# Head rows turned into values, outputs loaded in two stages, and list 2's block loads split between two queues

### What does this kernel compute?

```python
# third feed-forward: gates from an attention over list 2 (16 = 4 heads x 4 experts)
h = (x_flat @ W_gat).reshape(M, HEADS, NUM_EXPERTS)
e = jax.nn.leaky_relu(a_src[src] + a_dst[dst], negative_slope=0.2)
e_max = jax.ops.segment_max(e, dst, num_segments=M)            # maxima of list 2
...
for ei in range(NUM_EXPERTS):                                  # 4 experts
    hh = jax.nn.gelu(x @ W1[ei] + b1[ei], approximate=False)
    out = out + g[..., None] * (hh @ W2[ei] + b2[ei])

# fourth graph layer, on the layer norm of x
h = (feat @ W.T).reshape(N, H, D)                              # 8 heads of 32
e = jnp.einsum('ehd,ehd->eh', h[src], h[dst]) * (1.0 / jnp.sqrt(jnp.float32(D)))
m = jax.ops.segment_max(e, dst, num_segments=N)
ex = jnp.exp(e - m[dst])
s = jax.ops.segment_sum(ex, dst, num_segments=N)
msg = h[src] * (ex / s[dst])[:, :, None]
out = jax.ops.segment_sum(msg, dst, num_segments=N)
```

### What was edited?

List 2's blocks: GpSimd loads the whole first block, and of every other block the second table's half, while SyncE loads the first table's half; the buffer in `XT` comes first. The wait for the stores of the outputs moves from SyncE, before the barrier, to ScalarE and to the load that needs them. The outputs' loads: only chunk 0 and the weights are issued in the gates' stage, chunks 1 to 4 and the first three masks in the norm's stage; those masks lie in `ROWS` now. Values: `Y256` is no longer a product of the normalized tiles with the weights; the head rows `HT` are transposed instead, a chunk later, and two tiles are copied at a time. ScalarE takes the next chunk's square root before it copies the head rows. `l2h_pool` runs on GpSimd after `pairs_pool`; semaphores that cross stages are added to a list (not shown).

```diff
@@ -1223,10 +1223,12 @@
                 spread(sp, f"l2e_stored{n % 4}", outs_rows(e)[:, 4 * c:4 * c + 4, :], O_ST[n % 4])
                 if c == NC - 1 and e + 2 < E_LATE:
                     load(e + 2)
-            for b in range(4):
-                sp.wait_ge(sem(f"l2e_stored{b}"), LOADED * E_LATE * NC // 4)
             sp.wait_ge(sem("l2e_rows_in"), 4 * LOADED)
             stage_end(sp)
+
+        def outs_stored(eng):
+            for b in range(4):
+                eng.wait_ge(sem(f"l2e_stored{b}"), LOADED * E_LATE * NC // 4)
 
         def early_pe(pe):
             H1, _ = hidden(M_LATE)
@@ -1295,14 +1297,19 @@
         def outs_ahead(sp):
             spread(sp, "outs_loaded_first", OUTS[0], outs_rows(0)[:, 0:T - 1, :])
 
+        def outs_chunk(sp, c):
+            for e in (1, 2, 3):
+                spread(sp, f"outs_loaded{c}", OUTS[e][:, 4 * c:4 * c + 4, :], outs_rows(e)[:, 4 * c:4 * c + 4, :])
+
         def outs_sp(sp, then):
 
             spread(sp, "outs_loaded_first", OUT_LAST, outs_rows(0)[:, T - 1, :])
-            for c in range(NC):
-                for e in (1, 2, 3):
-                    spread(sp, f"outs_loaded{c}", OUTS[e][:, 4 * c:4 * c + 4, :], outs_rows(e)[:, 4 * c:4 * c + 4, :])
-                if c == 1:
-                    ahead(sp, then)
+            outs_chunk(sp, 0)
+            ahead(sp, then)
+            stage_end(sp)
+            for c in range(1, NC):
+                outs_chunk(sp, c)
+            masks_ahead(sp)
             stage_end(sp)
 
         ECOL = sb("ECOL", [128, 4, 16])
@@ -1625,17 +1632,18 @@
         XT_FLAT = XT[:].rearrange("p b n -> p (b n)")
         BLOCKS = {1: [[flat(WORK, b * N, HT2, 2 * P)] for b in range(4)],
                   2: [[flat(v, at + c * N, HT2, 2 * P) for c in range(2)] for v, at in
-                      ((WORK, 0), (WORK, 2 * N), (XT_FLAT, 0))]}
+                      ((XT_FLAT, 0), (WORK, 0), (WORK, 2 * N))]}
 
         def unit_of(n):
 
             return n // 4 * 2 + n % 2, n // 2 % 2
 
-        def nbmax_load(sp, s, tables, m):
+        def nbmax_load(sp, s, tables, m, which=(0, 1), landed="_blocks"):
             bufs = BLOCKS[len(tables)]
             r, g = m // 2, m % 2
-            for table, to in zip(tables, bufs[m % len(bufs)]):
-                spread(sp, f"{s}_blocks{m % len(bufs)}", to,
+            for c in which[0:len(tables)]:
+                table, to = tables[c], bufs[m % len(bufs)][c]
+                spread(sp, f"{s}{landed}{m % len(bufs)}", to,
                        table[0:PAIRS, :].rearrange("(t p n) o -> p t (n o)", p=P, n=N)
                        [:, HT2 * g:HT2 * (g + 1), 2 * P * r:2 * P * (r + 1)])
 
@@ -1643,6 +1651,24 @@
 
             for m in range(len(BLOCKS[len(tables)])):
                 nbmax_load(sp, s, tables, m)
+
+        def l2h_sp(sp):
+
+            for m in range(1, T):
+                if m >= 3:
+                    sp.wait_ge(sem("l2h_turned"), 2 * (m - 3) + 2)
+                nbmax_load(sp, "l2h", pairs2, m, (0,))
+            stage_end(sp)
+
+        def l2h_pool(pool):
+
+            pool.wait_ge(sem("l2e_p"), E_LATE * NC * M_LATE)
+            nbmax_load(pool, "l2h", pairs2, 0, (0, 1), "_second")
+            pool.wait_ge(sem("l2h_open"), 1)
+            for m in range(1, T):
+                if m >= 3:
+                    pool.wait_ge(sem("l2h_turned"), 2 * (m - 3) + 2)
+                nbmax_load(pool, "l2h", pairs2, m, (1,), "_second")
 
         def nbmax_sp(sp, s, tables, kept):
             nb = len(BLOCKS[len(tables)])
@@ -1666,8 +1692,13 @@
             bufs = BLOCKS[n_tables]
             for n in range(UNITS_N):
                 m, b = n // 2, n % 2
-                if b == 0:
-                    pe.wait_ge(sem(f"{s}_blocks{m % len(bufs)}"), LOADED * n_tables * (m // len(bufs) + 1))
+                if b == 0 and n_tables == 1:
+                    pe.wait_ge(sem(f"{s}_blocks{m % len(bufs)}"), LOADED * (m // len(bufs) + 1))
+                elif b == 0:
+                    from_pool = 1 if m % len(bufs) == 0 else 0
+                    if m:
+                        pe.wait_ge(sem(f"{s}_blocks{m % len(bufs)}"), LOADED * (m // len(bufs) + 1 - from_pool))
+                    pe.wait_ge(sem(f"{s}_second{m % len(bufs)}"), LOADED * (m // len(bufs) + 1 + from_pool))
                 if n >= 2:
                     pe.wait_ge(sem(s + "_mask"), 2 * (n - 1))
                 for j in range(HT2):
@@ -1683,6 +1714,8 @@
             return heads * (n + 1) + 2 * (n // 4) + max(0, n % 4 - 1)
 
         def nbmax_act(act, s, heads, masks, kept):
+            if not kept:
+                outs_stored(act)
             for n in range(UNITS_N):
                 b = 3 * (n % 2)
                 act.wait_ge(sem(s + "_turned"), n + 1)
@@ -1934,6 +1967,7 @@
             l2j_row3(sp, 1)
             for n in range(3, NC * T):
                 if n == T:
+                    outs_stored(sp)
                     outs_ahead(sp)
                 if n >= T and n % T == 5 and n // T + 1 < NC:
                     sp.wait_ge(sem("l2j_added"), T * (n // T))
@@ -2138,11 +2172,13 @@
 
         H, DH = 8, 32
         G4 = H // 2
+        MASKS_AHEAD = 3
         HT = ROWS[:, 0:2, :]
         NEG_ROW = ROWS[:, 2, :].bitcast(BF16).rearrange("p (m n) -> p m n", m=2)
         ONES_B, NIDENT_B, IDENT_B = (ROWS[:, 3, 64 * q:64 * q + 64].bitcast(BF16) for q in range(3))
         ONES_32 = ROWS[0:P, 3, 192:192 + DH]
-        MASK_IN = [flat(WORK, u * (N // 2), N // 2).bitcast(BF16) for u in range(4)]
+        MASK_IN = [(flat(ROWS[:].rearrange("p a b -> p (a b)"), 8 * N - (u + 1) * (N // 2), N // 2) if u < MASKS_AHEAD
+                    else flat(WORK, 0, N // 2)).bitcast(BF16) for u in range(4)]
         MX3 = G
         NEGS = sb("NEGS", [P, 96 + T * H * 3], BF16)
         NEG = [NEGS[:, 96:].rearrange("p (t h q) -> p t h q", h=H, q=3)[:, :, :, q] for q in range(3)]
@@ -2155,7 +2191,7 @@
 
         NORM_IN = flat(WORK, T * D, 8, D)[0:P]
         TURNED = [flat(WORK, T * D + 8 * D + u * 2 * CH, 2, CH) for u in range(2)]
-        PROD_BANKS, H_BANKS = (4, 5), (6, 7)
+        VALUE_BANKS, H_BANKS = (4, 5), (6, 7)
 
         def l3_norm_dve(dve):
             st = Steps(dve, "l3g_steps")
@@ -2210,6 +2246,18 @@
             stage_end(dve)
 
         def l3_norm_pe(pe):
+            def values(c):
+
+                pe.wait_ge(sem("l3g_h"), 2 * c + 2)
+                for q in range(2):
+                    if c:
+                        pe.wait_ge(sem("l3g_out"), 2 * (c - 1) + q + 1)
+                    for t in (4 * c + 2 * q, 4 * c + 2 * q + 1):
+                        for m in range(2):
+                            at = t % 2 * D + m * 128
+                            ins = pe.transpose(PS[0:P, VALUE_BANKS[q], at:at + 128], HT[:, m, t * P:(t + 1) * P], IDENT[:])
+                    ins.then_inc(sem("l3g_prod"), 1)
+
             pe.wait_ge(sem("ahead_loaded"), 16 * 4)
             for c in range(NC):
                 for t in range(4 * c, 4 * c + 4):
@@ -2220,14 +2268,9 @@
                         ins = pe.transpose(PS[0:128, t % 4, b * P:b * P + P], NORM_IN[:, t % 8, b * 128:(b + 1) * 128],
                                            IDENT[0:P, 0:P])
                     ins.then_inc(sem("l3g_turned"), 1)
-                for t in range(4 * c, 4 * c + 4):
-                    pe.wait_ge(sem("l3g_kept"), t + 1)
-                    if t >= 2:
-                        pe.wait_ge(sem("l3g_out"), t - 1)
-                    for b in range(2):
-                        ins = pe.matmul(PS[0:P, PROD_BANKS[t % 2], 0:D], TURNED[c % 2][:, b, t % 4 * P:(t % 4 + 1) * P],
-                                        T_W[:, b, :], start=b == 0, stop=b == 1)
-                    ins.then_inc(sem("l3g_prod"), 1)
+                if c:
+                    values(c - 1)
+                pe.wait_ge(sem("l3g_kept"), 4 * c + 4)
                 for m in range(2):
                     if c:
                         pe.wait_ge(sem("l3g_h"), 2 * (c - 1) + m + 1)
@@ -2235,13 +2278,23 @@
                         ins = pe.matmul(PS[:, H_BANKS[m], 0:CH], T_W[:, k, m * 128:(m + 1) * 128],
                                         TURNED[c % 2][:, k, :], start=k == 0, stop=k == 1)
                     ins.then_inc(sem("l3g_hp"), 1)
+            values(NC - 1)
             stage_end(pe)
 
         def l3_norm_act(act):
+            def root(c):
+                act.wait_ge(sem("l3g_var"), c + 1)
+                act.activation(C20[2][:, four(c)], RSTD[:, four(c)], ACT.Sqrt).then_inc(sem("l3g_std"), 1)
+
+            def values(c):
+                for q in range(2):
+                    act.wait_ge(sem("l3g_prod"), 2 * c + q + 1)
+                    act.activation(Y256[:, 4 * c + 2 * q:4 * c + 2 * q + 2, :],
+                                   PS[0:P, VALUE_BANKS[q], :].rearrange("p (t d) -> p t d", d=D), ACT.Copy
+                                   ).then_inc(sem("l3g_out"), 1)
+
+            root(0)
             for c in range(NC):
```

(26 more changed lines are left out.)

### What does the profiler show before the change?

How to read it: one execution, slowest core, us unless ns; L and a number is a source line. 1 busy time by engine, 2 the same in 40 slices (tenths; PEclk the granted TensorE clock), 3 DMA queues, 4 the chain that set the end, 5 groups by cost and what they waited for, 6 DMA issues and landing times.

```text
span 6031.2 us, 70726 instructions
## 1 busy us (share of the span) xinstructions
PE 4989.3 (83%) x23594; PEld 2971.4 (49%) x23658; DVE 3745.8 (62%) x7306; ACT 1625.8 (27%) x2761; POOL 3028.0 (50%) x2051
## 2 busy tenths in 40 slices
PE   5767666666879898998967979789987999999999
PEld 3444434434445576556756656673323333222366
DVE  6798668876576602111234521598997998777744
ACT  2111111112212201220122211127872002666521
POOL 5778888888888888888878877200000000000000
PEclk8887777777899988999878879899998999999999
DMA  7767666675544597558898967994442111222200
GB/s 190 154 137 139 124 129 123 128 104 63 16 11 11 8 109 69 11 13 102 93 190 104 97 40 77 162 189 127 123 121 58 30 30 31 81 81 81 78 11 28
DMA packets 558646, 523.50 MB, mean 87 GB/s; under 512 B 263681, under 2 KB 489924, under 8 KB 557209
## 3 DMA queue, kind: packets, MB, share of 16 engines
q1 hardware_dynamic: 295610, 427.94, 31.9%
q0 software_dynamic: 261696, 90.13, 23.9%
q10 hardware_dynamic: 1028, 1.52, 0.1%
HBM read 365.60 MB, written 153.76 MB: 86 GB/s over the span
## 4 chain that ended last, share of the span: by engine, by line
PE 53%; DVE 18%; DMA 9%; issue 7%; SPq 6%; POOL 5%; ACT 1%; DVEq 0%; ACTq 0%; POOLq 0%
PE PS L2435 6%; PE PS L1057 6%; PE PS L1448 6%; SPq L188 5%; PE PS L1029 5%; PE PS L2272 5%; DVE MXS L2313 4%; DVE XT L545 3%; DVE WORK L2076 3%; PE PS L1040 3%; PE PS L1762 3%; DMA WORK<-x_table,WORK 3%; DVE ROWS L545 2%; PE PS L1254 2%; PE PS L1243 2%
## 5 line engine op out<-in xcount | busy, mean ns | idle before, releaser
L760 POOL DMA_INDIRECT pairs<-PAIR_CNT,PAIR_IDX x1364 | 2148.0, 1575 | 488.6 <-issue 445.4
L545 DVE SCALAR_TENSOR_TENSOR XT<-PS,ROWS 128x1024 f32<-128x1024 f32 (+1 forms) x704 | 693.9, 1048 | 165.0 <-PE PS L515 147.7
L822 POOL DMA_INDIRECT sums<-WORK,XT x340 | 531.3, 1563 | 170.8 <-issue 99.2
L2506 DVE SCALAR_TENSOR_TENSOR WORK<-WORK 125x1000 f32<-125x1000 f32 x400 | 462.1, 1197 | 152.7 <-ACT WORK L2474 151.9
L632 PE MATMUL PS<-WORK,IDENT 125*125 125x256 f32 x680 | 277.0, 497 | 266.9 <-DMA WORK<-x_table,WORK 266.5
L2272 PE MATMUL PS<-ROWS 32*125 32x500 f32 x3200 | 450.9, 633 | 28.9 <-DVE MXS L2313 19.2
L2313 DVE TENSOR_REDUCE MXS<-PS 125x4 f32<-125x2000 f32 x200 | 438.7, 2235 | 22.2 <-PE PS L2293 18.2
L2474 ACT ACTIVATE WORK<-PS 125x1000 f32<-125x1000 f32 x400 | 380.0, 1002 | 239.2 <-PE PS L2423 239.2
L515 PE MATMUL PS<-ROWS 128*128 128x512 bf16 x704 | 253.0, 481 | 231.4 <-DVE XT L545 168.5
L675 ACT ACTIVATE WORK<-PS 125x256 f32<-125x256 f32 x340 | 131.0, 385 | 1158.3 <-PE PS L632 1158.3
L1057 PE MATMUL PS<-WORK 128*125 128x256 f32 x1760 | 407.7, 386 | 3.6 <-ACT WORK L1126 3.6
(11 more groups left out here) (344 smaller groups left out, 7931.8 us busy)
## 6 DMA issues: line engine op xcount, KB each, us to landing
WORK<-pairs SPq DMA_DIRECT2D x400, 218.8 KB
pairs<-ROWS SPq DMA_DIRECT2D x75, 976.6 KB, 7.1
WORK<-pairs SPq DMA_DIRECT2D x48, 1093.8 KB
WORK<-pairs SPq DMA_DIRECT2D x80, 546.9 KB
pairs<-PAIR_CNT,PAIR_IDX POOLq DMA_INDIRECT x1364
WORK<-pairs SPq DMA_DIRECT2D x40, 382.8 KB
XT<-pairs SPq DMA_DIRECT2D x12, 1093.8 KB
mask_t<-ROWS SPq DMA_DIRECT2D x40, 273.4 KB
```

The lines of the kernel that those rows point to most:

```text
L545: dve.scalar_tensor_tensor(junk[:, slot:slot + width // SUPER, :].rearrange("p a n -> p (a n)"), PS[:, bank + (0 if both else h):bank + (2 ...
L760: pool.indirect_dma_start(table, bass.IndirectOffsetOnAxis(idx[:, n:n + 1], 0), cnt[:, n:n + 1], None, compute_op=ALU.add).then_inc(sem(do ...
L822: pool.indirect_dma_start(sums[c], bass.IndirectOffsetOnAxis(SROW[:, k:k + 1], 0), SUMMED[:, k % 8, :], None, compute_op=ALU.add).then_inc ...
L2506: dve.scalar_tensor_tensor(E3[q % 8], E3[q % 8], 1.0, A3[n % 4][0:P].unsqueeze(1).to_broadcast([P, 2, CH]), ALU.min, ALU.mult).then_inc(se ...
```

### How fast was the old version?

| | us |
|---|---|
| median of 3 runs (6040.74 to 6050.06) | 6041.06 |
| time of the profiled execution | 6033.05 |
| its span in the trace | 6031.2 |
| TensorE busy | 4989.3 (83%) |
| VectorE busy | 3745.8 (62%) |
| ScalarE busy | 1625.8 (27%) |
| GpSimd busy | 3028.0 (50%) |

### What did the forecast say?

VectorE was taken as the limit in list 2's maxima and soon in the norm stage's gating. Gains of 3, 14, 5 and 4 us summed to 26 us, so 6015 us, range 6003 to 6030 us.

### What happened to the run time?

| | before | after |
|---|---|---|
| median, us (lowest to highest, 6 runs each) | 6045.56 (6037.9 to 6066.12) | 6014.24 (6004.13 to 6025.85) |
| time of the profiled execution, us | 6033.05 | 6004.13 |
| its span, us | 6031.2 | 6002.3 |

What follows compares the result with a forecast made beforehand.

Steps and rivals of the forecast that it cites:

- list 2's maxima: Before list 2's first reduction: first block issued at about 3819 us against 3823.26, DMA sharing costs part; 3 us gained.
- the barrier after the gates: Before the third norm: VectorE's 14.72 us wait for SyncE, still issuing loads, goes almost whole; 14 us gained.
- the norm stage: Norm stage: 40 transposes replace 80 value products of 20.5 us in PE's chain; VectorE's gating soon limits; 5 us gained.
- the first mask: First mask's load, issued early: 4.1 us of PE wait goes; 4 us gained.
- The way to a slower end that was named: List 2's blocks: GpSimd issues half a block at the scatter's price, 15 us a block; about 6091 us.

### Why was the prediction right, and where it was not?

The forecast was 6015 us and the measured median 6014.24 us; the sum of 26 us stood against 31.3 us by the medians and 28.9 us by the spans. Its parts were further off than the total: 3 us for list 2's maxima, 14 us for the barrier after the gates, 5 us for the norm stage and 4 us for the first mask, where the traces show a loss, 14.5, 8.5 and 6.0 us. That the total came within 1 us is luck, since the sum was taken from a median of 6041.06 us and the kernel before then measured 6045.56 us.

**Main cause: SyncE's issuing no longer holds the barrier after the gates.** The prediction said that nearly all of VectorE's 14.72 us wait would go, 14 us. It went to 0.27 us, and the stage from 28.7 to 14.3 us. With all loads of the outputs put back into the gates' stage, and nothing else, the wait was 14.74 us again and the kernel took 6025.8 us, a ratio of 0.9979 to the kernel before (0.997 to 0.9988) where the whole change has 0.9941 (0.993 to 0.9952). The chunks issued behind the barrier still land in time: in the norm stage VectorE waits for no load, only 0.3 us for a square root and 0.3 us for the barrier:

The waits of VectorE in the norm stage of the kernel after (us in total, times, longest):

```profile
DVE RSTD L2227 <- ACT C L2287: 0.3, 1, 0.3
DVE X L2204 <- SPq L178: 0.3, 1, 0.3
```

**Second: the values.** The prediction counted 5 us for taking the value products out of TensorE's chain and named VectorE's gating as the new limit. The limit was right and the size too small: the norm stage fell from 65.7 to 57.2 us, 8.5 us. In the kernel after, VectorE's gating and statistics run almost without a gap for 45 us, 9.0 us a chunk, and TensorE follows with a tail of 12 us; before, each chunk took TensorE and ScalarE 10.6 us in a chain. With the products and ScalarE's old order put back together the stage was 65.95 us. That the products alone were the cause is not shown, for the square root's place in ScalarE's order changed with them, and the prediction did not count it. Before, the root stood behind the copies of the head rows, and VectorE waited 9.8 us for it in all; after, 0.3 us. The traces give an estimate of the order's share. Before, ScalarE began to normalize a chunk 1.13 us after it had begun the last copy of the chunk before (4571.22 to 4572.35 us), because the root and VectorE's next steps lay between; after, 0.51 us (4561.91 to 4562.42 us). Over four changes of chunk that is some 2.5 of the 8.5 us, and the products would be the rest; no run separates the two.

**Third: the first mask.** Counted as 4 us from TensorE's wait for the load (4.10 us), it gave 6.0 us up to the eleventh reduction. The other 2 us are not the load's: after the wait TensorE ran slowly. Chain of waits of the kernel before, at the stage's start:

```profile
4604.32 4.80 DMA WORK<-mask_t
...
4609.17 1.93 PE PS L2293 x4
4611.09 1.98 PE PS L2272 x8
```

The same pieces of the kernel after:

```profile
4581.85 1.12 PE PS L2326 x8
4582.96 1.00 PE PS L2351 x4
4583.99 2.25 DVE MXS L2371
```

Four mask matmuls took 1.93 us behind the wait and 1.00 us without it, eight score matmuls 1.98 and 1.12 us. The granted clock was 0.50 of full speed before, the lower level of 1.2 GHz, and 1.00 after. But the wait for the mask is not needed for that. With all loads of the outputs back in the gates' stage and the masks still early, the first eight score matmuls took 1.84 us and the four mask matmuls behind them 1.93 us, at a clock of 0.50 to 0.59, behind a wait of only 0.94 us at the barrier. In the other three experiments, with the masks early too, the same eight took 1.12 us. So these 2 us may be chance of the execution; no run puts the masks' loads back alone.

**The step that failed: list 2's maxima.** The prediction said that a first block issued by GpSimd at about 3819 us, some 2.6 us behind its last scatter, would gain 3 us, because sharing the DMA engines would give back only part of the earlier start. Both terms were wrong. The issue came 5.04 us behind the scatter, and 4.6 to 6.8 us in the three other kernels that issue the block this way, against 6.81 us in the kernel before; that it fell at 3819.92 us is chance, as the scatters ended 1.6 us earlier in this execution. And the block was there after 22.2 us instead of 13.8 us. VectorE's idle time before the first reduction rose from 29.7 to 40.0 us: 8.4 us of that is the landing, and 2.5 us the issue, which came 9.7 us after VectorE's last work instead of 7.3 us, as the scatters ended 4.65 us after that work.

DMA of the two kernels while the first block travels, each in the stretch from its issue to its landing (queue, packets, MB, share of the engines), first before, then after:

```profile
DMA packets 3233, 3.18 MB, mean 212 GB/s; under 512 B 58, under 2 KB 3233, under 8 KB 3233
...
q1 hardware_dynamic: 3233, 3.18, 100.5%
```

```profile
DMA packets 2619, 4.98 MB, mean 207 GB/s; under 512 B 105, under 2 KB 2003, under 8 KB 2619
...
q0 software_dynamic: 692, 3.08, 57.5%
q1 hardware_dynamic: 1927, 1.90, 40.4%
```

The engines move 207 GB/s for two queues and 212 GB/s for one. With one queue the block of 2.5 MB goes first, and 0.7 MB of the next one has moved by then; with two, 2.5 MB of blocks that are not yet needed go beside it, 1.90 MB of them from SyncE's queue. The Trainium skill, page "DMA: Bandwidth & Descriptors", section "Issuing engines are not separate DMA queues", says that loads issued by different engines run on the same 16 DMA engines and interleave; these two rows agree. With the later blocks held back until the first had landed, it took 13.9 us, which shows that the sharing was the cause; held back, they were late themselves, and VectorE's waits in the stage were 38.8 us, hardly less.

Six profiled executions, one of each kernel, show how much hangs on the order (us; the first column is the end of GpSimd's last scatter against the end of VectorE's last work before the barrier):

| kernel | scatter's end | issue to first matmul | idle before the first reduction | such waits in the whole stage |
|---|---|---|---|---|
| before | +0.4 | 13.8 | 29.7 | 31.4 |
| after | +4.6 | 22.2 | 40.0 | 40.0 |
| list 2's blocks by SyncE alone again | -0.7 | 13.2 | 27.8 | 33.8 |
| blocks 1 and 2 held until the first has landed | -0.8 | 13.9 | 28.5 | 38.8 |
| values as products again | -10.2 | 14.4 | 18.2 | 24.2 |
| outputs' loads all in the gates' stage again | -0.7 | 21.5 | 36.0 | 37.8 |

In the one execution where GpSimd ended its scatters well before the barrier, the block travelled without SyncE's loads for half its way, and the idle time was 18.2 us; in the two others that let SyncE's loads go at once, it met them from the start. An earlier first block is also partly paid back by later ones: where the first wait was 18.2 or 27.8 us, later waits of 6.0 us followed, 1.7 us where it was 29.7 us, and none where it was 40.0 us. A likely reason, argued and not tested, is that in the steady part VectorE and the DMA engines are both nearly full. One stretch of the kernel before (us, busy time of PE, PEld, DVE, ACT and POOL, TensorE's clock, DMA share, GB/s):

```profile
3900.00:3950.00 50.00, 40.16 (x344) 39.22 (x342) 49.86 (x77) 13.04 (x18) 0.00 (x0) 0.97 1.08 218
```

What list 2's part is worth in time stays open: with SyncE alone loading the blocks again the kernel took 6005.59 us, a ratio of 0.9945 (0.9929 to 0.9962), with the whole change 6014.24 us, a ratio of 0.9941 (0.993 to 0.9952). The kernel before had moved by 5.7 us between the two sets of runs. The gain does not need that part.

**The way to a slower end that was named** was GpSimd's issuing: 15 us for half a block at the price of a scatter. It did not come about. After the first blocks GpSimd issues half a block in 1.48 us:

```profile
3862.05 1.48 POOL L188 DMA_DIRECT2D WORK<-pairs  x2 [7.25 <-PE PS L1706]
```

The scatter's 1.54 us for 128 entries was the wrong measure; plain loads do not cost GpSimd by the piece in that way.

### What carries over to other kernels?

Where every engine meets at a barrier, read which of them arrives last: here it was SyncE issuing loads that the next stage only needed one by one, and moving the issue behind the barrier gave the 14.5 us that the profile showed as idle time. A second queue for loads gained nothing here, where the DMA engines were full already; it can pay only as far as its load travels before the others start, so compare the end of the issuing engine's earlier work with the barrier, over several executions. Where one edit removes work and reorders what is left, plan a run for each, or the cause stays open. And read the granted clock of the matmuls behind a wait: here they ran at half speed behind one of 4.10 us, and in another execution behind one of 0.94 us, so the time lost there is not a fixed price of the wait that was removed.

### What had not been expected of the hardware

- GpSimd issues a plain load of 1093.8 KB in 1,120 pieces of 1,000 B in 1.0 us or less, while a scatter of 128 entries takes it 1.54 us.
- The same bytes make fewer and larger packets when GpSimd issues them: over the whole execution SyncE's queue fell from 295,610 packets and 427.94 MB to 268,751 and 401.68 MB, GpSimd's rose from 261,696 and 90.13 MB to 267,744 and 116.39 MB. The 26.26 MB that moved were 26,859 packets (978 B each) and became 6,048 (4,342 B each), and the two queues together were no faster for it.
- Less work for TensorE went with slower products: the 40 head-row products took 17.6 us before, 21.9 us after, and 17.6 us again with the values as products. After the change eight of them took 3.53 us in some chunks, 4.71 us in others and 5.53 us in the first; before, the sixteen value products in front of them had the slow start (5.67 us in the first chunk, 3.71 us later). The granted clock from the first transposes to the stage's end was 0.94 of full speed (2.4 GHz) before and 0.85 after, so for part of that stretch it was at the lower level of 1.2 GHz, and 0.94 again with the products back; TensorE was busy for 45.42 of 54.30 us there before and for 35.97 of 45.90 us after, with waits for ScalarE between the chunks in both.
- The six kernels, alike up to there, reach the barrier before list 2's maxima between 3810 and 3824 us in one execution each, and GpSimd's scatters end between 10.2 us before and 4.6 us after it. A gain that hangs on who comes first there differs from run to run.
